# Five of seven first-layer chunks in split form, later lookups, a stacked dense part and a 39-column turn

## What was changed

Chunks 1 to 5 take the split form in place of chunks 2 and 5, and the places of chunks, casts and subtractions move. From group 4 on GpSimd issues its ten lookups behind the later pair products (none, none, none, 3, 3, 2, 2 in place of 2, 2, 2, 2, 2). The embeddings are turned by a product with a matrix of 39 columns in place of a transpose of 117. The dense rows of the first dense layer are stacked three times and split, so that one fp32r product does what a float32 product did; the rows of `gram[:, F]` are split as well, the weights are loaded later, and the last two dense layers are done in halves of the batch.

```diff
-SPLIT = (2, 5)
-SPLIT_HI_AT = {(0, 2): 0, (2, 1): 1}
-SPLIT_LO_AT = {0: 0, 3: 1}
+SPLIT = (1, 2, 3, 4, 5)
+SPLIT_HI_AT = {(0, 0): 0, (0, 5): 1, (1, 2): 2, (2, 0): 3, (2, 2): 4}
+SPLIT_LO_AT = {0: (0, 1), 1: (2,), 2: (3,), 3: (4,)}
...
+DENSE_AT = (1, 3)
+DENSE_SPLIT_AT = (1, 3)
...
-LAYER1_AT = {(0, 6): 0, (0, 9): 1, (1, 6): 2, (2, 3): 3, (2, 8): 4, (3, 1): 5, (3, 4): 6}
+LAYER1_AT = {(0, 4): 0, (0, 8): 1, (1, 4): 2, (1, 9): 3, (2, 4): 4, (2, 9): 5, (3, 4): 6}
...
                 for c in range(NC1):
-                    if i >= SPLIT_FROM and c in SPLIT_LO_AT:
-                        split_pairs(i, SPLIT_LO_AT[c])
+                    if i >= SPLIT_FROM:
+                        for k in SPLIT_LO_AT.get(c, ()):
+                            split_pairs(i, k)
                     make_pairs(i + 1, c)
-                    for q in ahead[:2]:
+                    now = 2 if i < SPLIT_FROM else 0 if c < 3 else 3 if c < 5 else 2
+                    for q in ahead[:now]:
                         gather(i + 2, q)
-                    ahead = ahead[2:]
+                    ahead = ahead[now:]
...
+                    if i == NG - 1 and (q, r) == DENSE_AT:
+                        act.wait_ge(dense_in, 16 * 6)
+                        nc.scalar.copy(pair_hi[:, :], dense).then_inc(dense_hi_made, 1)
+                        nc.scalar.copy(pair_lo[:, :], wt1_dense).then_inc(dense_hi_made, 1)
...
+            def split_dense():
+                dve.wait_ge(dense_hi_made, 2)
+                for split, raw, k in ((pair_hi, dense, 1), (pair_lo, wt1_dense, 2)):
+                    at = slice(k * PLACE_OF, (k + 1) * PLACE_OF)
+                    nc.vector.tensor_tensor(split[at, :], raw[at, :], split[at, :].bitcast(F32),
+                                            ALU.subtract).then_inc(dense_made, 1)
...
-                    last = nc.tensor.transpose(et[:, t * KC:(t + 1) * KC], rows[0:KC, group % 2, t * P:(t + 1) * P],
-                                               identity[0:KC, 0:KC])
+                    last = nc.tensor.matmul(et[:, t * F:(t + 1) * F], rows[0:KC, group % 2, t * P:(t + 1) * P],
+                                            one_of_each, start=True, stop=True)
...
-            pe.wait_ge(dense_in, 16 * 2)
-            top1(wt1_dense, dense, chunks=range(1))
             make_grams(NG * BATCHES - 1)
-            top1(wt1_dense, dense, chunks=range(1, H1 // P))
+            pe.wait_ge(dense_made, 2)
+            top1(pair_lo[:, :], pair_hi[:, :])
...
-            top1(wt1[:, 1, :], gram[:, F, :])
+            pe.wait_ge(ones_weights_made, 1)
+            pe.wait_ge(gram_hi_made, F - PLAIN + 1)
+            top1(ones_lo, cur_hi[:, F % 3, :])
+            top1(ones_hi, cur_hi[:, F % 3, :])
+            pe.wait_ge(gram_lo_made, F - PLAIN + 1)
+            top1(ones_hi, cur_lo[:, F % 3, :])
```

More of the change, by code:

```diff
@@ L74 @@
 NDENSE = 16
-LAYER1_AT = {(0, 6): 0, (0, 9): 1, (1, 6): 2, (2, 3): 3, (2, 8): 4, (3, 1): 5, (3, 4): 6}
+PLACE_OF = 32
+DENSE_AT = (1, 3)
+DENSE_SPLIT_AT = (1, 3)
+LAYER1_AT = {(0, 4): 0, (0, 8): 1, (1, 4): 2, (1, 9): 3, (2, 4): 4, (2, 9): 5, (3, 4): 6}
 E_TURN_AT = (0, 2)
@@ L152, in cin_tower @@
         raw_ids = sb("raw_ids", [P, NG + 2, LQ], I32)
-        idx = sb("idx", [P, NG, LQ], I32)
+        idx = raw_ids
         looked = sb("looked", [P, LOOKED, LQ, D])
-        const_sb = sb("const_sb", [P, P + SB])
+        const_sb = sb("const_sb", [P, P + SB + F])
         identity = const_sb[:, 0:P]
         same_sample = const_sb[:, P:P + SB]
+        one_of_each = const_sb[0:KC, P + SB:P + SB + F]
         rows = sb("rows", [P, 2 + NC1 + 2, ROW])
@@ L171, in cin_tower @@
         cur_lo = sb("cur_lo", [P, 3, ROW], F32R)
-        e_tile = sb("e_tile", [P, 2, GT, FG])
+        e_tile = sb("e_tile", [P, 2, GT, F])
         e_block = sb("e_block", [P, 2, GT, SB, FG])
@@ L179, in cin_tower @@
         z1 = sb("z1", [P, B])
[L180 to L183, removed]
+        wt1_sum = sb("wt1_sum", [P, H1])
+        small = e_block[:, NG % 2, :, :, :].rearrange("p t b f -> p (t b f)")
+        wt3 = small[:, 0:2]
+        bt1 = small[:, 2:6]
+        bt2 = small[:, 6:8]
         w1_raw = gram[:, 0:-(-F * M // B), :].rearrange("p a b -> p (a b)")[:, 0:F * M]
@@ L195, in cin_tower @@
         w2_hi, w2_lo = w1_hi, w1_lo
+        ones_hi, ones_lo = w1_hi[:, 0:H1], w1_lo[:, 0:H1]
         early = prod[:, 0, :, :].rearrange("p m s -> p (m s)")
@@ L199, in cin_tower @@
         h1 = early[:, 1024:3072].rearrange("p (c b) -> p c b", b=B)
+        wt1_ones = early[:, 1536:2048]
+        wt1_z3 = late[:, 2048:2560]
         h2 = late[:, 0:1024].rearrange("p (c b) -> p c b", b=B)
@@ L218, in cin_tower @@
         dense_zero = sem("dense_zero")
+        dense_hi_made = sem("dense_hi_made")
+        dense_made = sem("dense_made")
+        ones_weights_hi = sem("ones_weights_hi")
+        ones_weights_made = sem("ones_weights_made")
         top_in = sem("top_in")
+        ones_weights_in = sem("ones_weights_in")
+        z3_weights_in = sem("z3_weights_in")
         idx_made = sem("idx_made")
@@ L315, in split_ws_of, with bhalf @@
             return part[0:KC, k * M:(k + 1) * M]
+        def bhalf(h):
+            return slice(h * B // 2, (h + 1) * B // 2)
         def half(h):
@@ L408, in _ @@
             load_block(0)
[L409 to L412, removed]
+            sp.dma_start(wt1_sum[:, :], w_top1[0:M, :]).then_inc(weights_in, 16)
             for i in range(NG - 1):
@@ L426, in _ @@
             sp.wait_ge(dense_zero, 2)
-            sp.dma_start(wt1_dense[0:NDENSE, :], w_top1[3 * M:, :]).then_inc(dense_in, 16)
-            sp.dma_start(dense[0:NDENSE, :], dense_t).then_inc(dense_in, 16)
+            for k in range(3):
+                at = slice(k * PLACE_OF, k * PLACE_OF + NDENSE)
+                sp.dma_start(wt1_dense[at, :], w_top1[3 * M:, :]).then_inc(dense_in, 16)
+                sp.dma_start(dense[at, :], dense_t).then_inc(dense_in, 16)
+            sp.wait_ge(gram_done, grams_through((NG - 1) * BATCHES - 1))
+            sp.dma_start(wt3[:, :], w_top3).then_inc(weights_in, 16)
+            sp.dma_start(bt1[:, :], b_top1).then_inc(weights_in, 16)
+            sp.dma_start(bt2[:, :], b_top2).then_inc(weights_in, 16)
             sp.wait_ge(cur2_made, HALVES * (NT - 1))
+            sp.dma_start(wt1_ones, w_top1[M:2 * M, :]).then_inc(ones_weights_in, 16)
             sp.dma_start(wt2, w_top2.rearrange("(c p) n -> p c n", p=P)).then_inc(top_in, 16)
-            sp.wait_ge(y_copied, 1)
+            sp.wait_ge(cur2_made, HALVES * NT)
+            sp.dma_start(wt1_z3, w_top1[2 * M:3 * M, :]).then_inc(z3_weights_in, 16)
+            sp.wait_ge(y_copied, 2)
             sp.dma_start(y.rearrange("b o -> o b"), y_sb).then_inc(y_out, 16)
@@ L499, in _ @@
                 for c in range(NC1):
-                    if i >= SPLIT_FROM and c in SPLIT_LO_AT:
-                        split_pairs(i, SPLIT_LO_AT[c])
+                    if i >= SPLIT_FROM:
+                        for k in SPLIT_LO_AT.get(c, ()):
+                            split_pairs(i, k)
                     make_pairs(i + 1, c)
-                    for q in ahead[:2]:
+                    now = 2 if i < SPLIT_FROM else 0 if c < 3 else 3 if c < 5 else 2
+                    for q in ahead[:now]:
                         gather(i + 2, q)
-                    ahead = ahead[2:]
+                    ahead = ahead[now:]
+                assert not ahead
             for k in range(len(SPLIT)):
@@ L519, in _ @@
                                         ALU.subtract).then_inc(w2_lo_made, 1)
+            pool.wait_ge(ones_weights_hi, 1)
+            nc.gpsimd.tensor_tensor(ones_lo, wt1_ones, ones_hi.bitcast(F32),
+                                    ALU.subtract).then_inc(ones_weights_made, 1)
         @block.scalar
@@ L548, in copy_first_e @@
                 nc.scalar.copy(e_tile[:, 0, h * FIRST_T:(h + 1) * FIRST_T, 0:F],
-                               et[:, 0:FIRST_T * KC].rearrange("p (t f j) -> p t f j", f=F, j=JC)[:, :, :, 0]
+                               et[:, 0:FIRST_T * F].rearrange("p (t f) -> p t f", f=F)
                                ).then_inc(e_tile_made, 1)
@@ L562, in copy_e @@
                 nc.scalar.copy(e_tile[:, group % 2, :, 0:F],
-                               et[:, 0:GT * KC].rearrange("p (t f j) -> p t f j", f=F, j=JC)[:, :, :, 0]).then_inc(e_tile_made, 1)
+                               et[:, 0:GT * F].rearrange("p (t f) -> p t f", f=F)).then_inc(e_tile_made, 1)
             def copy_hi(group):
@@ L626, in _ @@
             act.wait_ge(last_gram_copied, RT // 2)
-            for f in range(PLAIN, F):
+            for f in range(PLAIN, F + 1):
+                if f == PLAIN + 3:
+                    act.wait_ge(ones_weights_in, 16)
+                    nc.scalar.copy(ones_hi, wt1_ones).then_inc(ones_weights_hi, 1)
                 if f >= PLAIN + 3:
@@ L636, in _ @@
```

(49 more changed lines are left out.)

## What the kernel has to compute

```python
e = jnp.stack([tbl_0[ids[:, 0]], ..., tbl_38[ids[:, 38]]], axis=1)     # 512 x 39 x 16
x0 = xk = e
for W in (f0, f1, f2):                      # 39*39 x 128, 128*39 x 128, 128*39 x 128
    z = jnp.einsum('bfd,bgd->bfgd', x0, xk).reshape(b, f * g, d)
    cur = jnp.einsum('bpd,pm->bmd', z, W)
    outs.append(cur)
    xk = cur
z = jnp.sum(jnp.concatenate(outs, axis=1), axis=-1)                    # 512 x 384
h = jnp.concatenate([z, dense_ctx], axis=1)                            # 512 x 400
h = jnp.maximum(h @ W_top1 + b_top1, 0.0)                              # 400 x 512
h = jnp.maximum(h @ W_top2 + b_top2, 0.0)                              # 512 x 256
y = h @ W_top3
```

## Where the time went without the edit

| | |
|---|---|
| median of 3 runs | 629.07 us (628.6 to 634.99) |
| the profiled execution | 628.96 us, its span 627.1 us |
| busy over the span | TensorE 97%, VectorE 88%, ScalarE 83%, GpSimd 56% |
| busy from 300 to 400 us | TensorE 100.00, VectorE 93.95, ScalarE 89.45, GpSimd 62.16 us |
| busy from 550 to 578 us | TensorE 26.80, VectorE 25.36, ScalarE 26.61, GpSimd 12.80 us |
| granted clock of TensorE | 1.00 in each of these stretches |

### Its profile

The page is one execution under the profiler, slowest core; times in us unless marked ns, Lnnn a source line. Parts: engine busy times, 40 slices in busy tenths (PEclk is TensorE's granted clock), DMA queues, the critical chain, the costliest instruction groups (busy, mean ns, idle before and its releaser), DMA issues.

```text
span 627.1 us, 10225 instructions
## 1 busy us (share of the span) xinstructions
PE 607.1 (97%) x2953; PEld 463.8 (74%) x2953; DVE 552.3 (88%) x1186; ACT 521.2 (83%) x1708; POOL 348.9 (56%) x308
## 2 busy tenths in 40 slices
PE   0899999999999999999999999999999999999998
PEld 0786777777777777777777777777777777776673
DVE  3597989899999999998999999999999899988880
ACT  2386888898888888889988898988898988999572
POOL 6784848486757475746576574847474330236300
PEclk9999999999999999999999999999999999999999
DMA  5654222323223232232322232222223110401000
GB/s 159 180 150 128 85 63 81 78 69 89 59 70 71 56 80 60 67 72 55 72 56 66 60 74 69 65 61 66 73 54 72 53 47 5 167 4 33 1 1 0
DMA packets 69998, 43.46 MB, mean 69 GB/s; under 512 B 48531, under 2 KB 55123, under 8 KB 69814
## 3 DMA queue, kind: packets, MB, share of 16 engines
q1 hardware_dynamic: 63098, 38.96, 22.2%
q0 software_dynamic: 5120, 1.29, 2.4%
q10 hardware_dynamic: 1724, 2.56, 1.3%
HBM read 39.44 MB, written 2.07 MB: 66 GB/s over the span
## 4 chain that ended last, share of the span: by engine, by line
PE 72%; POOL 10%; DMA 6%; ACT 4%; SPq 3%; issue 2%; DVE 1%; DVEq 0%; POOLq 0%
PE l L867 17%; PE l L869 16%; PE l L868 16%; PE l L797 8%; POOL looked L461 5%; ACT prod L605 4%; POOL rows L470 4%; DMA rows<-scratch 3%; PE l L823 2%; PE l L887 2%; DMA scratch<-looked 2%; DMA looked<-table,idx 1%; PE l L911 1%; PE l L908 1%; PE l L909 1%
## 5 line engine op out<-in xcount | busy, mean ns | idle before, releaser
L605 ACT ACTIVATE prod<-l,e_tile 128x128 f32<-128x128 f32 x1536 | 449.7, 517 | 37.3 <-PE l L869 29.8
L867 PE MATMUL l<-w_lo,cur_hi 128*128 128x512 f32 (+1 forms) x640 | 283.8, 443 | 1.6 <-issue 1.0
L869 PE MATMUL l<-w_hi,cur_hi 128*128 128x512 f32 (+1 forms) x640 | 247.1, 386 | 0.0
L868 PE MATMUL l<-w_hi,cur_lo 128*128 128x512 f32 (+1 forms) x640 | 246.9, 386 | 0.0
L706 DVE TENSOR_REDUCE cur<-prod 128x64 f32<-128x1664 f32 (+1 forms) x128 | 234.6, 1834 | 0.7 <-POOL prod L515 0.7
L736 DVE SCALAR_TENSOR_TENSOR acc<-l,e_tile,acc 128x128 f32<-128x128 f32 x704 | 201.2, 342 | 25.9 <-PE l L869 25.7
L470 POOL TENSOR_TENSOR rows<-rows 117x512 f32<-117x512 f32 x105 | 135.8, 1297 | 103.1 <-DMA rows<-scratch 101.8
L461 POOL DMA_INDIRECT looked<-table,idx x150 | 145.8, 972 | 35.9 <-issue 31.7
L867 PEld LDWEIGHTS l<-w_lo,cur_hi 128*128 128x128 f32 x640 | 120.2, 188 | 43.2 <-ACT prod L605 10.6
L868 PEld LDWEIGHTS l<-w_hi,cur_lo 128*128 128x128 f32 x640 | 120.5, 188 | 39.1 <-issue 19.5
L869 PEld LDWEIGHTS l<-w_hi,cur_hi 128*128 128x128 f32 x640 | 120.1, 188 | 24.6
(11 more groups left out here) (73 smaller groups left out, 306.5 us busy)
## 6 DMA issues: line engine op xcount, KB each, us to landing
rows<-scratch SPq DMA_DIRECT2D x120, 234.0 KB
looked<-table,idx POOLq DMA_INDIRECT x160, 2.5
rows<-f SPq DMA_DIRECT2D x1, 2496.0 KB, 9.6
e_block<-e_tile SPq DMA_DIRECT2D x128, 9.8 KB
rows<-scratch_first SPq DMA_DIRECT2D x12, 117.0 KB
gram<-f SPq DMA_DIRECT2D x1, 1344.0 KB, 9.7
scratch<-looked SPq DMA_DIRECT2D x15, 72.0 KB, 2.3
gram<-f ACTq DMA_DIRECT2D x1, 768.0 KB, 4.8
```

The source lines that it names most:

```text
L605: last = nc.scalar.activation(prod[:, par, :, r * FB + j], bank[:, j * M:(j + 1) * M], ACT.Copy, scale=e_tile[:, i % 2, q, f:f + 1])
L867: nc.tensor.matmul(out, hi, w1_lo[:, cols], start=True, stop=False)
L868: nc.tensor.matmul(out, lo, w1_hi[:, cols], start=False, stop=False)
L869: nc.tensor.matmul(out, hi, w1_hi[:, cols], start=False, stop=True).then_inc(layer2_bank, 1)
```

## Measured

The edit cost 7.7% of the run time.

The kernel became slower: 678.55 us (676.48 to 683.72, six runs) against 629.38 us, a ratio of 1.0769 with a 95% interval of 1.0718 to 1.0821. The profiled execution's span is 678.3 us against 627.1, 51.2 us more.

A forecast was written before the change was run, and what follows sets the result against it. TensorE was taken to bound the kernel, busy 100% from 300 to 400 us. 12 x (1.2 - 0.5) = 8 us, 10 x 1.3 = 13 us and about -1.5 at the end gave +19 us: 648 us, range 628 to 660.

The forecast's parts named there:

- the burst: GpSimd between chunk 4's and the next group's chunk 1's lo halves: TensorE stalls about 1.3 us in ten groups, 13 us.
- 20.9 us of GpSimd's work against 19.7 of TensorE's: From chunk 4's lo half to the next group's chunk 1's: five pair products, ten lookups, two lo halves outlast TensorE's work.
- count of 28 banks: TensorE's work between those lo halves, estimated as 28 banks less short ones, chunks and a turn: about 19.7 us.
- The wait before chunk 4: After bank 4 of the third tile: the lo half comes late, TensorE stalls about 1.2 us in each of twelve groups.
- The turn: Turn of embeddings in each group, made narrower (0.40 us before the change): counted as nothing.
- The end: Last group and dense layers: stacked dense part saves 1.8 us, ones part 0.7, two ScalarE casts cost 0.67 each; about -1.5.
- The savings: TensorE's chunks: plain costs 0.86 us, three split products 0.69; three more split chunks save 0.5 us a group, twelve groups.

## Afterwards

### Why the prediction was wrong

The forecast was 648 us, from 628 to 660; 678.55 us were measured. Slower was right, and so was the kind of loss (TensorE waiting for lo halves that GpSimd subtracts too late); the size was less than half, 19 us against 49.

**The main cause, which the forecast saw only in part.** The ten lookups moved behind the later pair products. There they form one burst in GpSimd's order, and GpSimd is late twice by it. With the lookups alone spread to where GpSimd had idled (2, 2, 0, 1, 2, 2, 1 behind the seven pair products) the kernel took 650.7 us, 27.9 less; TensorE, VectorE and ScalarE kept their instructions and their order. Put back exactly as before the change they gave 659.75 us. Of the 49 us, then, 28 are the place of the lookups; about 15 more went when chunk 4 was made plain again as well (below), and some 7 were left.

**Where that step failed.** The forecast priced the burst as one wait of 1.3 us before chunk 1, in ten groups, 13 us. That wait was there at 1.27 to 1.32 us, its size helped by luck: the forecast set 20.9 us of GpSimd's work against 19.7 of TensorE's, and the traces show 21.7 (one group after the change, 0.60 of it a wait for chunk 5's cast) against 20.24 (chunk 4 to chunk 1 in the kernel with the lookups spread). Its count of 28 banks is wrong as well: the program has 24 between these points, and it is 24 that give its 19.7. What the forecast left out is the other end: late lookups mean late rows. After the last one the trace shows 2.43 us until it lands, 3.45 for the write, 3.70 for the load, and the pair product that needs these rows stands in GpSimd's program ahead of chunk 3's subtraction. So chunk 3 waited as well, in nine groups, up to 2.09 us, 12.5 us in all; the forecast has nothing for it. GpSimd was followed in one direction only, from the burst to the next subtraction, and not around the loop to the burst again.

**The wait before chunk 4** was forecast at 1.2 us in twelve groups, from bank 1's products, the cast and the subtraction against three banks of TensorE: it was 1.21 to 1.23 us in ten of the twelve. With the lookups spread and chunk 4 plain again the kernel took 636.15 us, 14.5 less than with it split.

**What a wait costs.** The forecast counted a stall as the idle time alone. In the trace the first product after a wait takes 0.47 us in place of 0.40, and the one before it shows 0.39 us where its neighbours follow after 0.23; an estimate from these is 0.23 us more for each wait. It fits chunk 4: group by group 1.23 + 0.23, less 0.17 that three products save by their rows, is 1.29 us, and the groups with chunk 4 split and plain measured 35.86 and 34.59, 1.27 apart. For the 32 waits of the kernel after that is another 7 us.

**The turn was counted as nothing,** and no reason was given. It costs 0.4 us more a group: the four products of 39 columns show as eight instructions and take 0.82 us, the four transposes of 117 columns show as four and take 0.40, fifteen times. In both forms the instructions stand 0.10 us apart. The Trainium skill, "TensorE: Matmul & The Clock Gate", section "LDWEIGHTS (loading the stationary operand)", says that a weight load takes its columns divided by 1.2 in ns; an estimate by it is 107 ns for these loads of 128 columns. The trace's spacing of 0.10 us is near it, but the rows show a single load at 0.19 us for the products and 0.14 for the transposes, so that the loads set the spacing is not shown. The turn falls between chunk 4 and the next group's chunk 1; in the kernel after that stretch takes 21.70 us (314.02 to 335.72 us), which GpSimd's work fills but for 0.60 us, so part of the turn's price may lie hidden there. That was not tried.

**The end** was forecast at -1.5 us. From the last group's `make_grams` on, the new forms gave 1.6 us back together, but the last group up to there took 3.5 us more (69.4 against 65.9). The forecast had charged it two casts on ScalarE; on the chain after are VectorE's two subtractions for the dense part, 1.78 and 0.68 us.

**The savings** of three more split chunks were forecast at 0.5 us a group and are smaller than that: without waits and with the transposes, four split chunks in place of two take a group from 34.28 to 34.1 us, about 0.1 us a chunk where 0.17 had been counted.

### What to carry to other kernels

An engine that is half idle by its share of busy time can still set the period, if it runs in order and its work comes in a burst between two things that others wait for. When work is moved on such an engine, follow each result all the way around the loop: who waits for the moved work, who waits for what now stands ahead of it, and what the late result makes late one group on. A wait that the busiest engine shows is worth its length only if the loop behind it gets shorter as well; moving chunk 4, and chunk 5 behind it, to later places, where chunk 4's wait vanished, made this kernel 21 us slower (699.84 us), in part at a lower clock of TensorE.

### What the runs showed of the hardware

TensorE's granted clock fell in some stretches behind a wait. The windows of the kernel after: us, busy time of TensorE, weight loads, VectorE, ScalarE, GpSimd, granted clock, DMA share, GB/s.

```profile
228.00:231.00 3.00, 1.40 (x5) 1.18 (x6) 0.70 (x3) 1.37 (x6) 2.69 (x3) 0.94 0.09 14
231.00:234.00 3.00, 3.00 (x9) 2.35 (x8) 2.32 (x5) 1.04 (x4) 0.00 (x0) 0.50 0.51 160
234.00:237.00 3.00, 2.36 (x11) 1.68 (x10) 2.70 (x6) 2.91 (x10) 2.25 (x2) 1.00 0.01 3
```

In the first stretch TensorE was busy for only 1.40 of 3 us, with most of a wait of 1.92 us in it; in the next its clock was 0.50 (1.2 GHz) and then it was 1.00 (2.4 GHz) again. In the other such stretch, from 309 us on, behind a wait of 2.09 us, the chain shows products of 512 columns 0.43 us apart, not 0.23. Before the change the clock was 1.00 in every stretch of 3 us from 135 to 564 us. Another wait of 2.03 us, at 425.47 us, was followed by no fall. There were two such stretches of about 3 us in the groups of the kernel after, so at half the clock they explain, as an estimate, some 3 of the 49 us; in the kernel with chunk 4 moved later, whose waits are 4.4 us long, the mean granted clock was 0.966.
